# A wait on TensorE moved from the beginning of attention to its first product with v

## The diff under test

In TensorE's program of `att`, two waits are moved: the one for the pair's 24 expert sums (`su`), and the one for the column of ones in `va` (`vo`, written by VectorE at the projection's beginning). They stood ahead of the first scores; they now stand ahead of the first product of `P` with `va` (`f == 0`), which comes at step 3 of the attention. The scores of steps 0 and 2, and the chunks of the next projection at those steps, are ahead of it in TensorE's order.

```diff
@@ -818,8 +818,6 @@
                 qt, kt_, v_ = qT[p % 2], kT[p % 2], va[p % 2]
                 te.wait_ge(s["qt0"], 64 * (A + 1))
                 te.wait_ge(s["qt1"], 64 * (A + 1))
-                te.wait_ge(s["su"], (A + 1) * 24)
-                te.wait_ge(s["vo"], A + 1)
                 if A == 0:
                     te.wait_ge(s["rec"], 240)
                     te.wait_ge(s["sm"], 128)
@@ -838,6 +836,9 @@
                                       stop=True).then_inc(s["sg"], 1)
                     for f in ((e - 3, e - 2) if e % 2 == 1 and e >= 3 else ()):
                         ib, j = f // 16, f % 16
+                        if f == 0:
+                            te.wait_ge(s["su"], (A + 1) * 24)
+                            te.wait_ge(s["vo"], A + 1)
                         te.wait_ge(s["ex"], (A * 64 + f) * 2 + 2)
                         if j == 0 and A * 4 + ib:
                             te.wait_ge(s["oe"], (A * 4 + ib) * 2)
```

## What the kernel has to compute

```python
# layer 0: x = x + retention(layernorm(x)); x = x + ffn(layernorm(x))      x: (16, 2048, 1024)
# the second part, with H, E, DH, K = 8, 5, 64, 3:
ss = sigmoid(x @ Ws).reshape(b, t, H, E); sd = sigmoid(x @ Wd).reshape(b, t, H, E)
ss_g = ss * topk_mask(ss, K); md = topk_mask(sd, K); sd_g = sd * md
q5 = (x @ Wq).reshape(b, t, H, E, DH)
k5, v5 = split((x @ Wkv).reshape(b, t, 2, H, E, DH), axis=2)
q = einsum('bthed,bthe->bhtd', q5, sd_g)
k = einsum('bthed,bthe->bhtd', k5, ss_g)
v = einsum('bthed,bthe->bhtd', v5, ss_g)
attn = softmax(einsum('bhid,bhjd->bhij', q * DH ** -0.5, k))
out = einsum('bhij,bhjd->bihd', attn, v)
o5 = einsum('bthd,dm->bthm', out, Wo).reshape(b, t, H, E, 1024)
y = einsum('bthem,bthe->btm', o5, md)
```

## Baseline

| what | before |
|---|---|
| time, median of 3 (lowest to highest) | 1989.41 us (1988.04 to 1989.91) |
| the profiled execution: its time, its span on the slowest core | 1988.53 us, 1987.0 us |
| spans of the eight cores | 1966.8 to 1987.0 us |
| busy: TensorE, VectorE, ScalarE, GpSimd | 88%, 53%, 48%, 44% of the span |
| granted clock of TensorE, core 6 | 0.963 |
| the chain that ended last | TensorE 62% of the span (L799 37%), VectorE 14%, ScalarE 6% |

### One profiled run, no edit

One profiled execution on the slowest core, in us unless ns is written; L12 is line 12 of the kernel. 1 busy time (PEld: TensorE's weight loads), 2 busy tenths in 40 slices (PEclk: granted clock), 3 DMA queues, 4 the chain that ended last, 5 costly groups with the idle time before them and its releaser, 6 DMA issues.

```text
span 1987.0 us, 51377 instructions; the slowest of 8 cores (1966.8 to 1987.0 us)
## 1 busy us (share of the span) xinstructions
PE 1756.3 (88%) x18310; PEld 1114.7 (56%) x18532; DVE 1051.6 (53%) x2064; ACT 954.2 (48%) x1709; POOL 883.9 (44%) x1011
## 2 busy tenths in 40 slices
PE   4889898866779989898999999999999999999896
PEld 2556566544557555555555555556555555555453
DVE  5555544666666544646446453566743333333277
ACT  3444444433342116555555554544355455455682
POOL 2122223645534876566566644444444444444200
PEclk9999999988889989999999999999999999999799
DMA  8677984978743453443444332343432122101035
GB/s 178 132 105 124 130 118 83 157 154 146 152 109 58 91 131 73 82 95 97 86 97 83 74 44 44 62 115 111 127 68 36 31 38 36 31 12 31 2 128 192
DMA packets 264090, 181.83 MB, mean 92 GB/s; under 512 B 210146, under 2 KB 238948, under 8 KB 263844
## 3 DMA queue, kind: packets, MB, share of 16 engines
q1 hardware_dynamic: 187540, 133.70, 27.4%
q0 software_dynamic: 76304, 44.83, 17.4%
HBM read 152.01 MB, written 41.94 MB: 98 GB/s over the span
## 4 chain that ended last, share of the span: by engine, by line
PE 62%; DVE 14%; issue 8%; ACT 6%; DMA 4%; POOL 3%; DVEq 1%; SPq 1%; ACTq 0%; POOLq 0%
PE PJ L799 37%; PE PJ L672 5%; PE U L846 4%; ACT P L1351 4%; PE S L836 4%; PE PJ L681 4%; DVE prod L1104 3%; DVE Mf L967 3%; PE RB L836 2%; PE PJ L873 2%; DVE st L898 2%; DMA xs<-x 1%; PE PJ L863 1%; DVE sd L933 1%; DVE xs L1059 1%
## 5 line engine op out<-in xcount | busy, mean ns | idle before, releaser
L799 PE MATMUL PJ<-wF,xn 128*128 128x128 bf16 (+3 forms) x6047 | 897.9, 300 | 38.2 <-DVE prod L1104 22.7
L799 PEld LDWEIGHTS PJ<-wF,xn 128*128 128x128 bf16 x6144 | 519.5, 99 | 366.7 <-issue 118.8
L1104 DVE TENSOR_TENSOR prod<-PJ,gatesf 128x512 bf16<-128x512 f32 (+3 forms) x768 | 349.4, 486 | 606.1 <-PE PJ L799 602.4
L1351 ACT ACTIVATE P<-S,bias 128x512 bf16<-128x512 f32 x512 | 324.5, 686 | 535.5 <-PE S L836 532.6
L569 POOL TENSOR_TENSOR acc<-prod 128x256 f32<-128x256 bf16 x192 | 133.9, 698 | 495.8 <-DVE prod L1104 494.9
L672 PE MATMUL PJ<-xn,wB 128*128 128x512 bf16 x972 | 244.1, 400 | 24.2 <-issue 5.9
L846 PEld LDWEIGHTS U<-va,P 128*128 128x128 bf16 x4096 | 157.7, 99 | 45.5 <-issue 14.9
L1351 ACT ACTIVATE P<-PJ,bias 128x512 bf16<-128x512 f32 x256 | 179.0, 699 | 0.0
L1351 ACT ACTIVATE P<-RB,bias 128x512 bf16<-128x512 f32 x256 | 176.8, 691 | 0.0
L846 PE MATMUL U<-va,P 128*128 128x65 bf16 x4096 | 171.2, 195 | 1.9 <-ACT P L1351 0.4
L672 PEld LDWEIGHTS PJ<-xn,wB 128*128 128x128 bf16 x1024 | 97.5, 102 | 134.2 <-issue 40.8
(11 more groups left out here) (109 smaller groups left out, 2111.9 us busy)
## 6 DMA issues: line engine op xcount, KB each, us to landing
xs<-x SPq DMA_DIRECT2D x60, 512.0 KB, 5.1
wF<-Wkv POOLq DMA_DIRECT2D x16, 1280.0 KB, 10.5
x1d<-xs SPq DMA_DIRECT2D x32, 512.0 KB, 3.9
x1s<-x1d SPq DMA_DIRECT2D x32, 512.0 KB, 3.5
y<-x1s SPq DMA_DIRECT2D x32, 512.0 KB, 2.9
wB<-Wqkv POOLq DMA_DIRECT2D x48, 256.0 KB, 9.7
wF<-Wq POOLq DMA_DIRECT2D x8, 1280.0 KB, 11.2
rd<-rst SPq DMA_DIRECT2D x64, 128.0 KB, 2.7
```

The costliest lines, as they stand in the source:

```text
L799: mm = te.matmul(ps[:, o:o + c1 - c0], xn[b][:, a * T + t * 128:a * T + (t + 1) * 128], wF[kind][:, a * 640 + c0:a * 640 + c1], start=(a = ...
L1104: v.tensor_tensor(out=prod[gc % 3][:, i % 2 * 640 + c0:i % 2 * 640 + c1].rearrange("p (e j) -> p e j", j=64), in0=ps[:, o:o + c1 - c0].rea ...
L1351: sc.activation(out=P[f % 4][hh][:, :], in_=SR[(2 * k + hh) % 4][:, :], func=AF.Exp, bias=bias[:, 2 * (p % 2) + hh:2 * (p % 2) + hh + 1], ...
```

## Expected

TensorE was taken to pace the kernel from the first pair's attention on: 21.2 us idle removed, 3 us given back, 1 us of clock recovered, net 19 us; 1989.4 - 19.2 = about 1970 us, range 1965 to 1979.

## On the chip

The edit saved 1.5% of the run time.

| what | before | after |
|---|---|---|
| time, median of the runs | 1989.91 us | 1963.89 us |
| ratio of after to before, 95% interval | | 0.985 (0.9836 to 0.9864) |
| the profiled execution's time | 1988.53 us | 1959.90 us |
| its spans, eight cores | 1966.8 to 1987.0 us | 1944.0 to 1958.4 us |

The ratio is formed without disturbed executions, which the medians contain; it says that 1.5%, some 30 us, are gone (27 to 33 us by the interval).

What follows compares the result with a forecast made beforehand.

Steps and rivals of the forecast that it cites:

- The pause is removed, not moved: At the eight attention entries: TensorE's 21.2 us idle goes, v being complete when its first product with v is reached.
- The clock: After the first and longest idle: up to 2.7 us more could return from the granted clock, of which 1 was counted.
- 3 us given back as new waits: Elsewhere in the kernel: 3 us of the removed idle time come back as late bank evictions or shorter waits.
- The last pair: Its product with v still waits, but ScalarE is busy 75.57 of 90 us and starts earlier, so most gain stays.
- The feared slower case: Last pair: TensorE pauses at the product with v, clock stays 0.66 instead of 0.89; about 1991 us, chance of slower 0.02.

## Review

### Why the direction was right and the size was not

The main cause: TensorE, which paces this stage, stood still 21.2 us in eight pauses until GpSimd had stored the last sum of v, with scores and projection chunks queued behind the wait that need no v; and after most of these pauses (five of eight on core 6) it ran for some microseconds at half clock. The change took the pauses away, and with them the half clock behind all but the last. The predicted 1970 us had the mechanism, but counted on 19 us; the comparison gives about 30 us, and the median of 1963.89 us is just below the lowest time of the range, 1965 us.

- **The pause is removed, not moved: right.** The prediction held that v would be complete when TensorE met its first product with it. On core 6 that product waits 0.6 us, at one entry of eight, against 21.2 us ahead of the scores before; at the second entry v is complete 3.8 us before TensorE gets there, where some 5 us were forecast. With scores and exponentials begun two projection chunks later than before the change, and the wait where it was, the kernel still kept a ratio of 0.9873 to the kernel before, against the change's 0.985: 25 us saved of some 30. With the first four scores alone ahead of the wait it had only 0.9943, 11 us. So it is what TensorE does in the pause that counts, and not how early the exponentials start.
- **The clock: right in kind, far too small. This is the step that failed.** The prediction read the granted clock after the first and longest pause, where it was 0.66 over 8 us, and after the second, where it was 1.00, allowed 2.7 us and counted 1 us of recovered clock; the runs show about 7.4 us on core 6. It looked at two of the first seven entries. On core 6 the clock also fell to the lower level after the fourth, sixth and seventh pause (0.89 over 15 us each, behind pauses of 2.1 us). Between the first scores of the first and of the last pair, the kernel before took 1863.97 - 739.72 = 1124.3 us, the kernel after 1832.2 - 730.9 = 1101.3 us: 23.0 us less. Seven pauses lie in that stretch, 21.2 - 5.4 = 15.8 us. The rest, 7.2 us, is the clock: 10 us at 0.76 behind the first entry and three times 15 us at 0.89 lack 2.4 + 5.0 = 7.4 us of full clock. Counted over the whole stretch, core 6 spent 21.8 us at half clock before and 6.8 us after, which makes 7.5 us; away from the entries its clock fell twice in both kernels.
- **That this is the clock was shown by itself**: with extra products put into the pauses, so that nothing starts earlier and v is awaited as before, the ratio was 0.9974 (0.9960 to 0.9988); the clock behind the sixth and seventh pause rose from 0.89 to 1.00, 32 products there took 3.67 us in place of 4.87 us, and the distance of these two entries fell from 150.1 to 148.6 us. The fourth pause, which got no extra products, kept its 0.89 on the core shown and on four others, and was at 1.00 on three.
- **3 us given back as new waits: about right in sum, and partly elsewhere.** At the first entry 1.0 us is now spent on a bank that VectorE has not emptied yet. The last pair, for which the prediction expected most of the gain to stay, lost its pause of 3.93 us, but from its first scores to its last product with v it takes 1923.5 - 1832.2 = 91.3 us on core 6 where it took 1952.9 - 1864.0 = 88.9 us; its clock was 0.87 after and 0.89 before. Why it takes 2.4 us more was not tried. On cores 0 and 5 of the same execution it took 88.7 and 88.6 us, with a clock of 0.94, so the clock has a part in it; but core 6 before needed no more than that at 0.89, and the cause stays open.
- **The sum.** On core 6, from the beginning of the first pause or wait to the last product with v, 20.2 us of idle time and 7.4 us of clock, less 2.4 us in the last pair, make 25.2 us; measured are 1218.6 - 1193.7 = 24.9 us. On the eight cores of the two profiled executions this stretch is 24.8 to 31.9 us shorter, 27.3 us on their mean, and the cores' spans are 28.2 us shorter on their mean: nearly all of the gain lies in it. The mean is above core 6 by the clock and the last pair: between the first scores of the first and of the last pair the cores spent 24.8 us at half clock before and 6.8 us after on their mean, which makes 9.0 us of full clock, and the last pair takes 1.3 us longer on their mean; 20.2 + 9.0 - 1.3 = 27.9 us. Core 6 also began its first attention's wait earlier, at 729.8 us where it was 734.3 us before; that is scatter, since the eight cores did so 0.2 us earlier on their mean, one of them 7 us later. What is left to the 30 us lies within the interval of 27 to 33 us.

The feared slower case, a low clock through the whole last pair, did not come: 0.87 against 0.89.

The Trainium skill, "TensorE: Matmul & The Clock Gate", Part 1, says of the clock gate that watches TensorE's activity that its default state is throttled and activity releases it, and that it has two levels only, half and full. The traces agree: they hold no third level of the granted clock, and 0.89 over 15 us became 1.00 at the sixth and the seventh entry, where products were added to the pause. The Trainium skill, same page and part, also says that "the ramp penalty is <1% of a typical kernel span". The clock lost behind the pauses is within that, 7.4 us of 1987.0 us or 0.4%, and yet it was a quarter of the gain; over the whole span before, with a mean granted clock of 0.963, core 6 lacked 3.7%.

### What to carry to other kernels

A wait belongs directly ahead of the first instruction that needs what it waits for: independent work queued behind it on an engine that sets the pace is lost time, here 21.2 us in eight pauses. When such a pause on TensorE is priced, read the granted clock behind every one of its occurrences, not behind the first one or two: 5.0 of the 7.4 us here hung on three pauses of 2.1 us. And what a pause costs by itself can be told from what it costs through the clock by filling it with products whose results are overwritten.

### What the runs showed of the hardware

A pause of 2.1 us ahead of the scores was enough, at the sixth and seventh entry of core 6, for TensorE to start its scores at the lower level and stay there for some microseconds (0.89 over 15 us); a pause of the same 2.1 us at the third entry, or of 2.9 us at the second, left the clock of that core at 1.00. On core 3 of the same execution the same two pauses, 2.91 and 2.11 us, were followed by 0.77 and 0.89 over 15 us. With products in most of the pause, the clock stayed at 1.00 at the sixth and seventh, on all eight cores. So the length of the pause alone doesn't tell it in these traces. In the last pair, where ScalarE sets the pace (75.77 us busy in the 92 us from 1832 on core 6 after), the clock fell again after waits of 0.77 us and less. There the lower level costs less than its share: core 6 took 91.3 us at 0.87 and core 0 took 88.7 us at 0.94, so 6.5 us of full clock more were lacking on core 6 (11.9 against 5.3 us), and it took 2.6 us longer.
